# Second layer's keys projected inside the MLP's block, its stacks laid out by one-hot products

### Which function is being tuned?

```python
# end of layer 0
h = layer_norm(x, ln_mlp_scale, ln_mlp_offset)
x = x + (gelu(h @ w_fc1 + b_fc1) @ w_fc2 + b_fc2)
# layer 1 (x: 256 x 256, ctx: 512 x 256)
q = x @ Wq + bq                     # 32 heads of 8
k = ctx @ Wk + bk                   # 8 heads of 8
v = ctx @ Wv + bv
scores = einsum('bkgld,bksd->bkgls', q, k) / sqrt(8) + mask
attn = softmax(scores)
x = layer_norm(einsum('bkgls,bksd->bkgld', attn, v) @ Wo + bo + x)
```

### What does the change do?

The projection of the keys moves from the second layer's block to the end of the MLP's block on TensorE. The split of the mask moves from VectorE to GpSimd, in the same block, and GpSimd builds one-hot matrices (`masked_q`, `masked_k`) there. In layer 1 the stacks are no longer blanked and filled by transfers: products with the one-hot matrices put every row in its place in a PSUM bank (`lay`), and ACT evicts each bank into the stack, for the keys with a bias of one in the blank rows. The query chunk is made in two halves. The values are projected after the tenth score; some idle products between the scores give way to lays, and the turn of the normalised context comes after the fourteenth score, not the sixth.

```diff
@@ mlp, tensor
             last.then_inc(down_done, 1)
+            if early is not None:
+                early.project_keys(pe, sh)
+        if early is not None:
+            @block.gpsimd
+            def _(pool):
+                sel.clear_masked(pool)
+                sel.build_masked(pool, sh.ident[:])
+                early.split_mask(pool)
@@ mlp, vector
                 early.low(dve)
+                sel.build_columns(dve, sh.ident[:])
@@ MaskedEarly
-        dve.wait_ge(self.turned_loaded, 16)
+    def split_mask(self, pool):
+        pool.wait_ge(self.turned_loaded, 16)
         for n in range(2):
...
+            pool.tensor_tensor(self.mask_parts[:, n + 1, :], whole, upper_half(whole), ALU.subtract).then_inc(self.mask_split, 1)
+    def project_keys(self, pe, sh):
+        pe.wait_ge(self.w_split, KD)
+        at = slice(D, D + KF1)
+        for k in range(KD):
+            last = mm3(pe, sh.one(5)[0:KF1, :], self.w_hi[:, k, at], self.w_lo[:, k, at], sh.ctx_hi[:, k, :], sh.ctx_lo[:, k, :], k == 0, k == KD - 1)
+        last.then_inc(self.keys_projected, 1)
@@ masked_attention
+        chunks = ("x", "q0", "q1", "v")
+        c_bank = dict(x=sh.one(4), k=sh.one(5), q0=sh.one(6), q1=sh.one(4), v=sh.one(7))
+        lays = [("k", 0), ("q", 0, 0), ("q", 0, 1), ("k", 1), ("q", 1, 0), ("q", 1, 1)]
+        lay_bank = dict(zip(lays, map(sh.one, (3, 5, 6, 3, 5, 6))))
@@ sync
-                sp.wait_ge(setup_done, 4)
-                sp.wait_ge(chunk_used, used["k"])
-                for r in range(3):
-                    sp.dma_start(k_stack[O][r:P:4, :].bitcast(FP32), k_part[r % 2][O * 32:O * 32 + 32, :].bitcast(FP32)).then_inc(k_loaded[O], 16)
-                sp.wait_ge(chunk_used, used["q"])
-                for r in range(3):
-                    sp.dma_start(q_stack[O][r:P:4, :, :].bitcast(FP32), q_part[r // 2][:, O, :].bitcast(FP32)).then_inc(q_loaded[O], 16)
...
             next_weights.load(sp)
-            load_stacks(0)
             early.load_terms(sp)
             load_shift(0)
-            load_stacks(1)
@@ gpsimd
-            for i in range(2):
-                pool.memset(k_stack[i][:].bitcast(FP32), 1.0).then_inc(setup_done, 1)
-                pool.memset(q_stack[i][:].bitcast(FP32), 0.0).then_inc(setup_done, 1)
@@ tensor
+            def lay(x):
+                n = n_lay[x]
+                if n > 3:
+                    pe.wait_ge(laid_used, n - 3)
+                if x[0] == "k":
+                    pe.wait_ge(sel.masked_ready, 6)
+                    pe.wait_ge(chunk_used, used["k"])
+                    for part in range(2):
+                        last = pe.matmul(lay_bank[x], sel.masked_k[0:KF, part, x[1], :], k_part[part][:], start=part == 0, stop=part == 1)
+                else:
+                    _, O, pair = x
+                    pe.wait_ge(chunk_used, used["q0" if O == 0 else "q1"])
+                    for j in range(2):
+                        for part in range(2):
+                            last = pe.matmul(lay_bank[x][:, j * Q:(j + 1) * Q], sel.masked_q[:, part, 2 * pair + j, :], q_part[part][:, O, :],
+                                             start=part == 0, stop=part == 1)
+                last.then_inc(laid_out, 1)
...
-            for x in chunks:
-                chunk(x)
-            idle_products(pe, sh, sh.one(3), 10)
+            chunk("x")
+            idle_products(pe, sh, sh.one(7), 3)
+            lay(("k", 0))
+            chunk("q0")
+            chunk("q1")
+            idle_products(pe, sh, sh.one(7), 2)
+            lay(("q", 0, 0))
+            idle_products(pe, sh, sh.one(7), 2)
+            extra = {1: ("q", 0, 1), 3: ("k", 1), 5: ("q", 1, 0), 7: ("q", 1, 1)}
             for n in range(16):
                 scores(n // 8, n % 8)
-                if n == 5:
+                if n in extra:
+                    lay(extra[n])
+                elif n == 9:
+                    chunk("v")
+                    pe.wait_ge(laid_used, len(lays))
+                elif n == 13:
                     context_norm.turn(pe, sh.ident[:], norm_bank)
                 elif n % 2:
                     idle_products(pe, sh, sh.one(3), 2)
@@ scalar
+            def use_laid(x):
+                act.wait_ge(laid_out, n_lay[x])
+                if x[0] == "k":
+                    act.activation(k_stack[x[1]][:], lay_bank[x], ACT.Identity, bias=sel.ones_masked[:, 0:1]).then_inc(laid_used, 1)
+                else:
+                    _, O, pair = x
+                    act.activation(q_stack[O][:, 2 * pair:2 * pair + 2, :], lay_bank[x].rearrange("p (j q) -> p j q", j=2), ACT.Copy).then_inc(laid_used, 1)
...
+            for x in lays[1:]:
+                use_laid(x)
             context_norm.normalise(act)
+            next_weights.high(act, range(4))
             context_norm.scale(act, norm_bank)
@@ vector
-            context_norm.inverse(dve)
-            sel.build_columns(dve, sh.ident[:])
...
+            context_norm.inverse(dve)
             for first in (0, 32, 64):
...
             for n in range(16):
                 maximum(n // 8, n % 8)
+                if n == 11:
+                    dve.wait_ge(chunk_done, made["v"])
+                    dve.wait_ge(values_blank, 1)
+                    for t in range(ST):
+                        last = dve.tensor_tensor(values[:, t, 0:KV1 * (HD1 + 1)]...)
@@ Selectors
+        flat = self.copies[:].rearrange("p a b c -> p (a b) c")
+        self.masked_q = flat[:, 0:2 * H1, :].rearrange("p (n h) c -> p n h c", n=2)
+        self.masked_k = flat[:, 2 * H1:2 * H1 + 4, :].rearrange("p (n o) c -> p n o c", n=2)
+    def build_masked(self, pool, ident):
+        pool.wait_ge(self.masked_blank, 1)
+        for n, r in ((0, 0), (0, 1), (1, 2)):
+            pool.tensor_copy(self.masked_q[:, n].rearrange("p h (i r) -> p h i r", r=4)[:, :, :, r],
+                             ident.rearrange("p (i h) -> p h i", h=H1)).then_inc(self.masked_ready, 1)
+        for n, r in ((0, 0), (1, 1), (0, 2)):
+            pool.tensor_copy(self.masked_k[0:KF1, n].rearrange("p o (i r) -> p o i r", r=4)[:, :, :, r],
+                             ident[0:KF1, 0:KF1].rearrange("p (o i) -> p o i", o=2)).then_inc(self.masked_ready, 1)
```

More of the change, by code:

```diff
@@ L1024, in low, with mlp @@
             pool.tensor_tensor(self.out_lo[:, k, :], self.full[:, k, :], self.out_hi[:, k, :].bitcast(FP32), ALU.subtract).then_inc(self.split, 1)
-def mlp(nc, sh, name, gelu, cols_dram=None, b2_dram=None, xn=None, first=None, tokens=None, eps=None, early=None, context_norm=None, weights=None,
+def mlp(nc, sh, name, gelu, cols_dram=None, b2_dram=None, xn=None, first=None, tokens=None, eps=None, early=None, sel=None, context_norm=None, weights=None,
         out_dram=None, out_stored=None):
@@ L1200, in __init__ @@
         self.mask_terms = sb("mask_terms", [96, 8, 2 * Q])
-        self.weights_loaded, self.small_loaded, self.mask_loaded, self.w_high, self.w_split, self.turned_loaded, self.mask_split, self.terms_loaded = map(
-            sem, "weights_loaded small_loaded mask_loaded w_high w_split turned_loaded mask_split terms_loaded".split())
+        (self.weights_loaded, self.small_loaded, self.mask_loaded, self.w_high, self.w_split, self.turned_loaded, self.mask_split, self.terms_loaded,
+         self.keys_projected) = map(
+            sem, "weights_loaded small_loaded mask_loaded w_high w_split turned_loaded mask_split terms_loaded keys_projected".split())
     def load(self, sp):
@@ L1261, in masked_attention @@
         attn_hi, attn_lo = (sb(f"attn_{n}", [P, KD, Q], FP32R) for n in ("hi", "lo"))
-        names = ("setup_done values_blank cols_ready select_ready chunk_done chunk_high chunk_used q_high "
-                 "k_loaded0 k_loaded1 q_loaded0 q_loaded1 scores_done max_done shift_turned shift_high shift_copied shift_ready shift_loaded "
+        names = ("values_blank cols_ready select_ready chunk_done chunk_high chunk_used q_high "
+                 "laid_out laid_used scores_done max_done shift_turned shift_high shift_copied shift_ready shift_loaded "
                  "st_done exp_done av_done av_copied back_done back_copied inv_ready back_used turn_done attn_high attn_ready "
                  "out_done out_copied result_steps result_ready")
-        (setup_done, values_blank, cols_ready, select_ready, chunk_done, chunk_high, chunk_used, q_high,
-         k_loaded0, k_loaded1, q_loaded0, q_loaded1, scores_done, max_done, shift_turned, shift_high, shift_copied, shift_ready, shift_loaded,
+        (values_blank, cols_ready, select_ready, chunk_done, chunk_high, chunk_used, q_high,
+         laid_out, laid_used, scores_done, max_done, shift_turned, shift_high, shift_copied, shift_ready, shift_loaded,
          st_done, exp_done, av_done, av_copied, back_done, back_copied, inv_ready, back_used, turn_done, attn_high, attn_ready,
          out_done, out_copied, result_steps, result_ready) = map(sem, names.split())
```

(82 more changed lines are left out.)

4 lines of the change are left out of this document (1 added, 3 removed).

### Where does the old version spend its time?

One profiled execution on the slowest core, in us unless ns is written; L12 is line 12 of the kernel. 1 busy time (PEld: TensorE's weight loads), 2 busy tenths in 40 slices (PEclk: granted clock), 3 DMA queues, 4 the chain that ended last, 5 costly groups with the idle time before them and its releaser, 6 DMA issues. The chain is left out here.

```text
span 561.4 us, 11142 instructions; the slowest of 8 cores (546.7 to 561.4 us)
## 1 busy us (share of the span) xinstructions
PE 505.9 (90%) x3869; PEld 400.7 (71%) x3869; DVE 379.7 (68%) x1036; ACT 319.2 (57%) x711; POOL 222.6 (40%) x308
## 2 busy tenths in 40 slices
PE   6879998999987789999999878999998988899886
PEld 6677998989887679998998676444446644667655
DVE  4679994878996488776787496578716682445425
ACT  3445664656554366766776334377763579254833
POOL 3266665645540376565678004242212014200530
PEclk8988998999999699999999999599999999989979
DMA  7921015121111011016000146301000020004000
GB/s 231 333 79 40 2 48 158 58 95 31 45 58 57 0 54 61 11 48 200 1 1 2 16 157 185 86 5 41 22 3 0 1 76 4 1 1 151 2 12 11
DMA packets 15612, 33.49 MB, mean 60 GB/s; under 512 B 2594, under 2 KB 7555, under 8 KB 15044
## 3 DMA queue, kind: packets, MB, share of 16 engines
q1 hardware_dynamic: 15124, 31.98, 18.1%
q10 hardware_dynamic: 432, 0.79, 0.6%
HBM read 29.76 MB, written 0.13 MB: 53 GB/s over the span
## 5 line engine op out<-in xcount | busy, mean ns | idle before, releaser
L424 POOL TENSOR_TENSOR probs<-probs,denom 128x512 f32<-128x512 f32 x64 | 66.8, 1044 | 78.6 <-DVE denom L830 78.6
L417 POOL TENSOR_TENSOR w_lo<-lent,w_hi 128x512 fp32r<-128x512 f32 x32 | 41.3, 1292 | 33.9 <-DVE w_hi L356 18.8
L1573 DVE CUSTOM_DVE_ANT_0 l1masked<-bank,l1mask 128x512 f32<-128x512 f32 x64 | 41.6, 689 | 18.4 <-PE bank L1401 11.8
L819 DVE CUSTOM_DVE_ANT_0 junk<-bank,zeros,lk_logit 128x512 bf16<-128x512 f32 x64 | 47.5, 745 | 6.6 <-ACT learned_e L701 2.7
L698 ACT ACTIVATE probs<-bank,neg_max 128x512 f32<-128x512 f32 x64 | 44.0, 688 | 12.5 <-DVE neg_max L819 12.5
L836 DVE TENSOR_TENSOR pt_lo<-bank,pt_hi 128x512 fp32r<-128x512 f32 x64 | 43.6, 682 | 6.2 <-ACT pt_hi L709 6.1
L709 ACT ACTIVATE pt_hi<-bank 128x512 fp32r<-128x512 f32 x64 | 38.1, 595 | 14.8 <-PE bank L578 14.7
L1518 ACT ACTIVATE l1pt<-bank 128x512 f32<-128x512 f32 x64 | 34.7, 595 | 18.2 <-PE bank L1432 17.7
L578 PE MATMUL bank<-ident,probs 128*128 128x128 f32 x256 | 39.5, 277 | 4.8 <-POOL probs L424 4.8
L41 PE MATMUL bank<-ctx_hi 128*128 128x512 f32 x121 | 38.8, 460 | 2.4 <-PEq L1740 1.0
L33 PE MATMUL bank<-pt_hi,v_hi 128*128 128x256 f32 x128 | 38.7, 302 | 2.4 <-DVE pt_lo L836 2.4
(11 more groups left out here) (417 smaller groups left out, 1585.0 us busy)
## 6 DMA issues: line engine op xcount, KB each, us to landing
lent<-in_kv_dram SPq DMA_DIRECT2D x15, 512.0 KB, 3.6
fcraw<-in_wq_dram SPq DMA_DIRECT2D x9, 256.0 KB, 5.8
lent<-in_lk_dram SPq DMA_DIRECT2D x2, 1024.0 KB, 10.4
wo_raw<-in_wo_dram SPq DMA_DIRECT2D x1, 2048.0 KB, 22.5
wo_raw<-in_wo_dram SPq DMA_DIRECT2D x8, 256.0 KB, 3.7
fcraw<-in_fc_dram SPq DMA_DIRECT2D x2, 1024.0 KB, 7.2
fcraw<-in_l_w_dram SPq DMA_DIRECT2D x2, 1024.0 KB, 5.0
fcraw<-in_mlp_dram SPq DMA_DIRECT2D x2, 1024.0 KB, 6.4
```

What stands on the lines that cost most here:

```text
L417: pool.tensor_tensor(w_lo[:, p % 2, at:at + 2], raw, w_hi[:, p % 2, at:at + 2].bitcast(FP32), ALU.subtract).then_inc(w_split, 1)
L424: pool.tensor_tensor(probs[:, g % RING, :], probs[:, g % RING, :], denom[:, at].broadcast_to([P, S]), ALU.mult)\
L819: dve.tensor_tensor_reduce(out=junk[:, g % 2, :], in0=s_bank(g), in1=zeros[:].broadcast_to([P, S]), scale=-SC0, scalar=lk_logit[:, qt, h:h ...
L1573: dve.tensor_tensor_reduce(out=masked[:, n % 2:n % 2 + 1, :], in0=s_bank(n).rearrange("p (c k) -> p c k", c=1), in1=mask[:, qt:qt + 1, :], ...
```

### What were the times without the change?

| | |
|---|---|
| time, median of 3 runs | 561.85 us (561.44 to 562.31) |
| profiled execution: time, span of its slowest core | 563.17 us, 561.4 us |
| spans of the 8 cores | 546.7 to 561.4 us |
| mean granted TensorE clock of the cores | 0.953 (slowest core) to 0.984 |
| PE, DVE, ACT, POOL busy on the slowest core | 90%, 68%, 57%, 40% |

### Did it help?

New time over old: 1.019, so slower.

| | before | changed |
|---|---|---|
| time, median of 4 runs each | 561.64 us (559.12 to 562.31) | 572.22 us (565.81 to 574.38) |
| ratio | | 1.019, interval 1.0122 to 1.0257 |
| profiled execution: time, span of its slowest core | 563.17 us, 561.4 us | 574.38 us, 572.6 us |
| spans of the 8 cores | 546.7 to 561.4 us | 560.0 to 572.6 us |
| granted TensorE clock of the cores, mean | 0.953 to 0.984 | 0.935 to 0.959 |

A forecast was written before the change was run, and what follows sets the result against it. A serial chain from the first MLP's last products to the second layer's steady loop was taken to bound the time; 1.7 + 3.0 - 0.5 = 4.2 us gained gave 557.5 us, between 551.5 and 562.5, with 0.77 for faster.

The forecast's parts named there:

- the fill: From the queries' low part to the first score: products and an eviction replace transfers, 3.5 us gained, perhaps 0.5 taken back.
- the term of the MLP's end: End of the first MLP's block: mask split leaves VectorE for GpSimd, TensorE projects keys there instead; 1.7 us gained, not 2.5.
- the term of the scores: Sixteen scores before the loop: near 15 us at full clock, up to 4 more than before at half clock; 0.5 lost in mean.
- The prediction's adverse case: Half clock stays over the scores with more TensorE work, and a further half-clock stretch lies in the loop: about 564 us.

### Why was the prediction wrong?

The prediction summed three stretches, 1.7 us gained at the MLP's end, 3.0 in filling the stacks and 0.5 lost in the scores, and forecast 557.5 us. The kernel took 572.22. The mechanism it saw in the fill was right; the term of the MLP's end had the wrong sign, the term of the scores was too small, and the largest loss was in a stage that it gave no term: the steady loop behind the scores.

**The main cause: the loop.** The sum priced the loop at nothing. It took 57.9 us in the mean of the cores, against 52.1. The change turns the normalised context after the fourteenth score instead of the sixth. ACT and GpSimd work in the order of their programs, and both have the turned context ahead of the first group's shift. So the transfer of the shift's low part, which used to be issued 4.2 us ahead of the loop, was issued 1.1 us behind its first product. TensorE stood 2.68 us for it on the slowest core and 0.98 to 2.82 us on the others, where no core of the kernel before had waited, and on all eight the granted clock fell to half (1.2 of 2.4 GHz) within 6 us of the loop's first product. With nothing but the shift put ahead of the context on both engines, no core waited there, the loop took 51.9 to 52.0 us on all eight cores and the ratio to the kernel before fell from 1.019 (1.0122 to 1.0257) to 1.0048 (0.9998 to 1.0098). By the middle of these intervals that is about three quarters of the loss. It was not the half clock of the scores that ran on into the loop: with idle products added that held the clock over the scores the loop was still 58.1 us, and with the shift first the slowest core's scores ran at 0.64 and its loop at 1.00.

On the clock, the rows show what TensorE did before it fell: in the kernel with added idle products it was busy 2.16 of the 4.90 us at the loop's start, and the next 6.8 us were at 0.50. The Trainium skill, in the page "TensorE: Matmul & The Clock Gate", section "Why this matters for your kernels", advises against idle gaps between bursts of products in the middle of a kernel, since they bring the lower rate back; the trace agrees, with the gap and the 0.50 just named.

**The MLP's stage: the sign was wrong.** The step was that VectorE is rid of the split of the mask once GpSimd does it, so that the block would end 1.7 us sooner; GpSimd's work had no price for VectorE. The tail behind the last gelu did get shorter, by 2.1 us (7.6 to 5.5 us from the split of the weights to the stream's turn). But ahead of it VectorE lost 6.4 us: its first cast took 1.84 us instead of 0.29 while GpSimd blanked the one-hot matrices, and two operations took 2.13 and 1.98 instead of 0.42 and 0.29 while GpSimd split the mask; TensorE waited 2.44 us for the parts that begin with that cast (0.42 before) and then ran at half clock for a stretch (0.50 from 325 to 327 us). The stage went from 15.6 to 18.8 us. GpSimd's part alone, put into the kernel before, gave the same 18.8 us and a ratio of 1.0039 (1.0004 to 1.0073), so it was not the keys' projection. And with the split put back on VectorE in the changed kernel, GpSimd only blanking and building the one-hot matrices, the stage still took 19.4 us: moving the split won about 0.6 us in this stage (2.6 with the fill behind it, which ran at half clock in that kernel), and the added work on GpSimd, which had no term, made the loss. The Trainium skill, page "SBUF — State Buffer", section "Who interferes with whom", says that VectorE and GpSimd share a pair of ports, that a cast in a two-port mode or an operation with two SBUF inputs can meet a GpSimd operation there, and that whichever comes second is blocked until the first has ended. The trace agrees: the cast of 0.29 us took 1.84 beside a blanking of 1.81 that had begun 0.11 us before it.

**The fill: right.** The step was that laying the stacks by products instead of transfers saves 3.0 us net. From the queries' low part to the first score it went from 5.0 to 1.9 us on the slowest cores, and from the stream's turn to the first score from 12.3 to 6.1 us in the mean. The second gain is partly luck of the clock: the core that was read before had its fill at full clock and took 10.1 us, three others spent 15.2 to 15.3 on it, and with fewer idle products behind the fill, which leaves the fill as it was, another execution took 10.7 in the mean.

**The scores: far too small a term.** The prediction counted 0.5 us lost in the mean, between a stage of near 15 us at full clock and up to 4 us more than before at half clock. The stage took 18.1 us in the mean of the cores, 5.2 more. The 17.2 us that it compared with were those of one core, whose scores ran at half clock; five others took 11.2 to 11.3. In the changed kernel the half clock lay on the scores of all eight cores, on three for about 7 us (16.2 to 16.3 us in all) and on five for about 14 (19.2 to 19.4). Its price of the work was not far off: between scores 10 and 11 VectorE waits 4.67 us while TensorE makes the values (half clock), and with the values ahead of the scores and the context turned two scores earlier the stage took 13.1 us on the one core whose clock held, while the fill grew by 1.7, an estimate of 14.8 for the same work. On the slowest cores alone the scores lost 2.0 us and the fill won 4.0, so these two terms together came near the forecast there. Why the half clock lies on the scores is supported, not shown: with idle products added the clock held there on all eight cores, and with ten left out of the kernel before, and no work added, it lay on the scores of all eight (14.2 to 15.6 us).

**The other side as forecast.** The prediction's adverse case was the half clock over the scores with a further half-clock stretch in the loop, at 564 us. Both came, but it had neither the wait that comes before the second nor the MLP's loss.

The four stages add up to 8.0 us of the 11.8 by which the cores' mean span grew in the profiled executions (the median time grew by 10.6). The rest lies in layers that the change doesn't touch, 2.2 us ahead of these stages and 1.7 behind them; where the half clock falls there was not settled.

### What carries over to other kernels?

Moving work to an idle engine is priced by what that engine shares with the busy one: a GpSimd operation beside VectorE's casts and two-input operations can cost VectorE nearly the whole of GpSimd's duration (1.55 us here beside a blanking of 1.81). When a product moves to a later place, follow its eviction through the programs of all engines, for each works in order: what was behind it is late as well, here a small transfer that gates a loop. And a wait of 1 to 3 us on TensorE is to be priced with the half clock that may follow it, not by its own length: here the loop lost 5.8 us in the mean to waits of 0.98 to 2.82.

### What did the runs show of the hardware?

- VectorE's 128x256 cast took 0.29 us alone and 1.84 us beside a GpSimd blanking of 1.81 us; beside GpSimd's mask split of 3.93 us for two, two operations of VectorE took 2.13 and 1.98 us, against 0.42 and 0.29 without it.
- Full busy time does not say which clock is granted: the scores had TensorE busy 19.20 of 19.20 us at a granted clock of 0.64. With idle products added it was 1.00 on all eight cores of one execution; with ten taken away from the kernel before it was 0.63 on the core read.
